# A graph layer and a mixture of experts on one core: open pages first in the tail, and tiles combined beside the rest of the steps

## The chip, the cores and the metric

One core of one Trainium2 chip runs the whole program. The metric is device time in microseconds (us), the median of several executions. The engines are TensorE (PE; PEld is its weight load), VectorE (DVE), ScalarE (ACT), GpSimd (POOL) and SyncE (SP, which here issues DMAs); a DMA is issued from SP, ACT or POOL.

## The reference

```
x = x + relu(sum over edges into n of w_e * (LN(x)[src] @ W[etype]) + LN(x) @ loop_w + h_bias)   # 6250 nodes x 256, 106250 edges
z = LN(x)
logits = z @ gate_w + gate_b                              # 16 experts, the best 2 by softmax over the two
moe = sum over the 2 of share_k * (relu(z @ w1[e] + b1[e]) @ w2[e] + b2[e])   # 256 -> 512 -> 256
x = x + LN(z + moe) * gamma + beta
```

## The kernel before, in words

Nodes are cut into 49 tiles of 128 (`TILES`). The main loop takes one tile a turn. POOL gathers the source rows of its edges (`gather`, indirect DMAs), DVE builds one-hot weights (`hots`), PE sums and multiplies them, DVE adds the residual (`residual`), normalises (`norm2`), picks two experts for each node (`pick`) and gives each (node, expert) pair a place in a page (`place`). POOL scatters the normalised rows to their pages in `disp_d` (`scatter`). A page holds 128 rows of one expert. It is closed when its expert fills it, and closed pages are numbered in the order of closing.

The experts' work is done in `STEPS` = 113 steps, one page each: rows loaded (`xd`) and turned by PE (`turn_rows`), `up` (w1, then `relu` on ACT), `down` (w2), then on DVE the bias b2 is added (`add_b2`) into `yo`, which a DMA stores to `y_d`. The weights of each step are loaded anew into rings of `RING` = 3. Steps 0 to 73 (`MIXED_STEPS` = 74) run inside the main loop, two a turn, with DMAs issued by ACT (`load_rows`, `load_w1`, `load_w2`, `store_y`). `needed_build` says which tile's row of the page list (`moe_t`) a step needs. The tail, steps 74 to 112, has its DMAs on SP. The order there is: the remaining closed pages, then the 16 open (partly filled) pages, then spare steps.

ACT issues in program order. In turn 50 `step(72)` first keeps the turned rows and calls `load_rows(74)`, then `store_y(69)`, `load_w2(72)`, `relu(71)` and `load_w1(74)`; an instruction that waits holds all behind it.

When all steps are stored, POOL gathers each tile's two results from `y_d` (`gather_y`, 98 gathers), and SP loads the residual and the normalised row back from `pair_d` (stored in the loop by `store_pair`). DVE combines tiles in pairs (`mix`, `emit`), with a square root on ACT between them; SP stores each tile. Eight sets of buffers, `E_BUFS`, carry this; they lie in the place of `xnT_all`.

The core of the wait that parts the steps from the combine:
```
for i in range(RING):
    pool.wait_ge(yo_stored[i], 16 * len(range(i, STEPS, RING)))
```

## Time and profile before

| what | value |
|---|---|
| median of 3 runs | 1628.25 us (1628.13 to 1631.71) |
| profiled execution | 1630.43 us, of which the span 1628.6 us |
| busy in the span | PE 1289.7, DVE 858.7, ACT 307.0, POOL 1046.8 us |
| DMA | 371.50 MB, mean 228 GB/s |

All times in rows are counted from the start of the profiled span. Busy time is that of the profiled instructions; operations that overlap on one engine are counted once in a busy time, but each in full in a mean. A share of DMA above 1 means that the packets of 16 engines overlapped in the record.

### The profile page before, as it was taken

How to read it: one execution, taken by the hardware profiler on the slowest of the kernel's cores; microseconds unless marked ns; L12 is line 12 of the kernel's file. 1: busy time of each engine (PE TensorE's matmuls, PEld its weight loads, DVE VectorE, ACT ScalarE, POOL GpSimd, SP SyncE). 2: the span in 40 equal slices, each digit the busy share in tenths (PEclk: the TensorE clock that was granted, in tenths of full speed). 3: DMA queues.
4: the chain of work that ended last, by engine and by line, in shares of the span. 5: the costliest groups of instructions: out<-in, count | busy, mean ns of one | idle time of the engine just before them, and what ended most of it. 6: DMA issues, size and time to landing. Idle time of an engine off the chain costs nothing.

```text
span 1628.6 us, 32676 instructions
## 1 busy us (share of the span) xinstructions
PE 1289.7 (79%) x8412; PEld 1159.9 (71%) x8412; DVE 858.7 (53%) x3792; ACT 307.0 (19%) x907; POOL 1046.8 (64%) x1082
## 2 busy tenths in 40 slices
...
PEclk9898787887889999999999999999999999997555
...
GB/s 133 180 205 132 127 135 124 127 143 130 160 227 256 251 252 257 248 245 236 268 251 260 236 243 257 251 251 254 252 248 226 240 216 389 390 380 249 251 247 194
DMA packets 192309, 371.50 MB, mean 228 GB/s; under 512 B 43842, under 2 KB 117496, under 8 KB 192120
## 3 DMA queue, kind: packets, MB, share of 16 engines
...
q10 hardware_dynamic: 59748, 129.81, 23.3%
...
q8 instruction: 76, 1.25, 0.3%
q14 instruction: 113, 0.93, 0.2%
...
## 4 chain that ended last, share of the span: by engine, by line
POOL 33%; PE 32%; issue 18%; DVE 7%; DVEq 4%; DMA 2%; POOLq 1%; SPq 1%; ACT 1%; ACTq 0%; PEld 0%; PEldq 0%
POOL rows_all L596 25%; PE bank L1482 8%; PE bank L1493 8%; PE bank L1394 5%; PE bank L1438 4%; POOL disp_d L614 3%; POOL xnT_all L636 3%; PE bank L1335 3%; PE bank L1300 2%; POOL rows_r L604 2%; DVEq L383 1%; PE bank L1435 1%; DVE xnT_all L1275 1%; POOLq L383 1%; DMA rows_r<-xn_d,idx_r 1%
## 5 line engine op out<-in xcount | busy, mean ns | idle before, releaser
L596 POOL DMA_INDIRECT rows_all<-xn_d,idx_h x784 | 756.9, 965 | 254.7 <-issue 236.2
L1394 PE MATMUL bank<-hot_all,rows_all 128*128 128x128 f32 x3136 | 404.0, 283 | 30.0 <-DMA rows_all<-xn_d,idx_h 25.7
L1394 PEld LDWEIGHTS bank<-hot_all,rows_all 128*128 128x128 f32 x3136 | 377.4, 195 | 43.2 <-DMA rows_all<-xn_d,idx_h 23.0
L1482 PE MATMUL bank<-xdT,w_all 128*128 128x128 f32 x1808 | 228.0, 281 | 0.0
L1041 DVE SCALAR_TENSOR_TENSOR hot_all<-iota_n,dw_h 128x128 f32<-128x128 f32 x784 | 218.4, 346 | 5.7 <-issue 0.5
L1482 PEld LDWEIGHTS bank<-xdT,w_all 128*128 128x128 f32 x1808 | 219.1, 198 | 0.1
L636 POOL DMA_INDIRECT xnT_all<-y_d,slot_all x98 | 98.0, 1000 | 187.8 <-DMA y_d<-yo 158.3
L1493 PE MATMUL bank<-w_all,hT_all 128*128 128x256 f32 x904 | 214.1, 380 | 0.7 <-DVE yo L1199 0.6
L1438 PE MATMUL bank<-bas,zts 128*128 128x256 f32 x784 | 192.2, 402 | 0.0
L1438 PEld LDWEIGHTS bank<-bas,zts 128*128 128x128 f32 x784 | 162.0, 207 | 25.8
L1493 PEld LDWEIGHTS bank<-w_all,hT_all 128*128 128x128 f32 x904 | 163.6, 191 | 18.4 <-issue 1.2
L765 ACT ACTIVATE hT_all<-bank,w_all 128x128 f32<-128x128 f32 x452 | 129.0, 368 | 188.4 <-PE bank L1482 153.4
L714 ACT COPY zts<-bank 128x512 f32<-128x512 f32 x98 | 52.6, 589 | 472.2 <-PE bank L1394 457.6
L614 POOL DMA_INDIRECT disp_d<-pair,slot_all x98 | 97.3, 993 | 58.9 <-issue 40.2
L1199 DVE TENSOR_TENSOR yo<-bank,w_all 128x256 f32<-128x256 f32 x113 | 47.6, 421 | 136.5 <-PE bank L1493 136.3
L1394 PE MATMUL bank<-hot_r,rows_r 128*128 128x128 f32 x224 | 47.6, 344 | 85.7 <-issue 46.2
L1394 PEld LDWEIGHTS bank<-hot_r,rows_r 128*128 128x128 f32 x224 | 35.4, 226 | 96.8 <-issue 96.8
L1086 DVE TENSOR_TENSOR pair<-bank,hb 128x256 f32<-128x256 f32 x49 | 20.8, 425 | 147.4 <-PE bank L1438 141.8
L1435 PE MATMUL bank<-lw,xnT_all 128*128 128x256 f32 x196 | 64.1, 458 | 15.8 <-ACT zts L714 15.8
L719 ACT ACTIVATE sd_c<-mv_c,eps 128x1 f32<-128x1 f32 x49 | 14.4, 295 | 328.8 <-DVE mv_c L1092 322.2
L1106 DVE TENSOR_TENSOR lg<-bank,gb 128x16 f32<-128x16 f32 x49 | 8.5, 174 | 119.9 <-PE bank L1451 119.9
L604 POOL DMA_INDIRECT rows_r<-xn_d,idx_r x56 | 53.5, 955 | 17.1 <-issue 17.1
...
## 6 DMA issues: line engine op xcount, KB each, us to landing
w_all<-w_in ACTq DMA_DIRECT2D x74, 640.0 KB, 5.8
...
w_all<-w_in SPq DMA_DIRECT2D x39, 640.0 KB, 5.9
...
```

Source lines behind the costliest of these rows:

```text
L596: g.indirect_dma_start(out=rows[k], out_offset=None, in_=xn_d, in_offset=bass.IndirectOffsetOnAxis(ap=idx_h[t % IDX_RING][:, k:k + 1], axi ...
L604: g.indirect_dma_start(out=rows_r[b][:, :], out_offset=None, in_=xn_d, in_offset=bass.IndirectOffsetOnAxis(ap=idx_r[b][:, 0:1], axis=0),). ...
L614: g.indirect_dma_start(out=disp_d, out_offset=bass.IndirectOffsetOnAxis(ap=slot_all[:, 2 * t + k:2 * t + k + 1], axis=0), in_=pair[t % PAI ...
L636: g.indirect_dma_start(out=y_e[i][k], out_offset=None, in_=y_d, in_offset=bass.IndirectOffsetOnAxis(ap=slot_all[:, 2 * t + k:2 * t + k + 1 ...
L714: last = s_.copy(zts[:, h, :], zt[h][:, :])
L765: last = s_.activation(hT[s % RING][:, f, :], h_p[s % 2][:, f * P:(f + 1) * P], ACT.Relu, bias=w1_s[s % RING][:, 2 * FF + f:2 * FF + f + 1])
L1041: return v.scalar_tensor_tensor(to.rearrange("p (b n) -> p b n", b=BASES), span.unsqueeze(1).to_broadcast([P, BASES, SPAN]), dw[:, 0:1], d ...
L1394: last = mm(windowed(h, at), rows_[:, h * P:(h + 1) * P], hot_.rearrange("p (b n) -> p b n", b=BASES), start=start, stop=stop, skip_group_ ...
L1435: mm(sums, xnT_all[:, t, k, :], lw[:, k, :], start=(k == 0), stop=False)
L1438: last = mm(sums, zts[:, h, b * P:(b + 1) * P], bas[:, b, h, :], start=False, stop=(b == BASES - 1 and h == 1))
L1482: last = mm(h_p[s % 2][:, f * P:(f + 1) * P], w1_s[s % RING][:, k * FF + f * P:k * FF + (f + 1) * P], xdT[s % RING][:, k, :], start=(k == ...
L1493: last = mm(y_p[:, 0:D], hT[s % RING][:, f, :], w2_s[s % RING][:, f * D:(f + 1) * D], start=(f == 0), stop=(f == 3))
```

## The change

- **Order of the tail.** Steps 74 to 89 (up to `OPEN_END` = 90) are the 16 open pages; the closed pages from number 74 on follow as steps 90 and up, then spare ones. Step 74 therefore needs the list of the last tile. The list is built one time less (`BUILDS`).
- **Bias.** From step 90 on b2 is a product of a row of ones with one row of b2 on PE, the first of `down`, and ACT copies the result out (`keep_y`). DVE has no part in those steps.
- **Gate of the gathers.** `place` records for each expert and tile the number of a page closed. Pieces beside steps 74, 76 and 78 on DVE (`close_pages`, `last_closings`, `wanted_steps`) make of it, for each tile, the number of stored steps from which all of its pages are there: a maximum over all 16 experts of the page open after that tile. SP counts stored steps in order (`note_stored`), step s-5 at the end of its turn s. POOL loads a tile's number and waits for the count before its two gathers. `y_d` is gone: results go back into `disp_d`.
- **Residual in SBUF.** `residual` writes to `res`, in the place of `xnT_all`; `pair_d`, its stores and loads are gone. The combine uses x + sd * moe in place of z + moe, with eps scaled by sd^2.
- **Combine.** Batches of 7 tiles, 20 pairs of buffers; the root is three Newton steps on DVE from an integer guess; six or seven tiles are stored in one DMA.

```
-E_BUFS = 8
+E_BUFS = 20
+E_TILES = 7
+GUESS = 0x5F3759DF - (1 << 22) - (1 << 31)
...
+BUILDS = [t for t in range(BUILD_FIRST, TILES - 1, 2) if certain(t - 2) < MIXED_STEPS]
 def needed_build(s):
     for i, t in enumerate(BUILDS):
-        if certain(t) > s:
+        if s < MIXED_STEPS and certain(t) > s:
...
+STORED_BEHIND = 2
+SEEN_STORED = MIXED_STEPS - RING - STORED_BEHIND
...
+            def note_stored(n):
+                sp.wait_ge(yo_stored[n % RING], 16 * (n // RING + 1))
+                sp.nop(nofuse=True).then_inc(steps_stored, 1)
...
                 sp.wait_ge(yo_ready, s - RING + 1)
-                if s < STEPS:
+                if s < OPEN_END:
                     sp.dma_start(w2_s[s % RING], w2_cat[bass.ds(expert_of(s), P), :]).then_inc(w2_loaded[s % RING], 16)
-                sp.dma_start(y_d[bass.ds(row_of(s - RING), P), :], yo[s % RING][:, :]).then_inc(yo_stored[s % RING], 16)
+                elif s < STEPS:
+                    sp.dma_start(w2_s[s % RING][:, 0:4 * D], w2_cat[bass.ds(expert_of(s), P), 0:4 * D]
+                                 ).then_inc(w2_loaded[s % RING], 16)
+                    sp.dma_start(w2_s[s % RING][0:1, 4 * D:5 * D], w2_cat[bass.ds(expert_of(s), 1), 4 * D:5 * D]
+                                 ).then_inc(w2_loaded[s % RING], 16)
+                sp.dma_start(disp_d[bass.ds(row_of(s - RING), P), :], yo[s % RING][:, :]).then_inc(yo_stored[s % RING], 16)
                 if s + 2 < STEPS:
                     sp.wait_ge(hT_ready, s)
                     sp.dma_start(w1_s[(s + 2) % RING], w1_cat[bass.ds(expert_of(s + 2), P), :]
                                  ).then_inc(w1_loaded[(s + 2) % RING], 16)
-            sp.wait_ge(agg_done, TILES)
-            sp.wait_ge(pair_stored, 16 * TILES)
-            for t in range(E_BUFS):
-                load_pair(t)
-            for t in range(TILES):
-                i = t % E_BUFS
-                sp.wait_ge(o_ready, t + 1)
-                for at, n in x_rows(t):
-                    sp.dma_start(out[t * P + at:t * P + at + n, :], o_e[i][at:at + n, :]).then_inc(o_stored[i], 16)
-                if t + E_BUFS < TILES:
-                    load_pair(t + E_BUFS)
-            for i in range(E_BUFS):
-                n = sum(len(x_rows(t)) for t in range(i, TILES, E_BUFS))
-                sp.wait_ge(o_stored[i], 16 * n)
+                note_stored(s - RING - STORED_BEHIND)
...
+            for a in range(0, TILES - 1, E_TILES):
+                n = min(E_TILES, TILES - 1 - a)
+                sp.wait_ge(o_ready, a + n)
+                sp.dma_start(out[a * P:(a + n) * P, :].rearrange("(t p) d -> p t d", p=P),
+                             xnT_all[:, a:a + n, :, :].rearrange("p t k n -> p t (k n)")).then_inc(o_stored, 16)
+            sp.wait_ge(o_ready, TILES)
+            for at, n in LAST_PARTS:
+                a = (TILES - 1) * P + at
+                sp.dma_start(out[a:a + n, :], res[TILES - 1][at:at + n, :]).then_inc(o_stored, 16)
...
-                    pool.wait_ge(mixed, t - E_BUFS + 1)
+                    pool.wait_ge(o_ready, t - E_BUFS + 1)
+                stored = pool.value_load(stored_t[0:1, TILES - 1 - t:TILES - t], min_val=1, max_val=STEPS - SEEN_STORED)
+                pool.wait_ge(steps_stored, stored)
+                pool.nop(nofuse=True)
                 for k in range(2):
                     g.indirect_dma_start(
-                        out=y_e[i][k], out_offset=None, in_=y_d,
+                        out=y_e[i][k], out_offset=None, in_=disp_d,
...
-            for i in range(RING):
-                pool.wait_ge(yo_stored[i], 16 * len(range(i, STEPS, RING)))
-            pool.wait_ge(trash_zeroed, 16)
-            pool.wait_ge(slots_ready, TILES)
+            for p in range(ROUNDS):
+                pool.wait_ge(round_free[p], TILES + 1)
+            for k in range(2):
+                pool.wait_ge(sent[k], 16 * TILES)
+            pool.wait_ge(ends_known, 1)
...
+            def keep_y(s):
+                act.wait_ge(mm2_done, s + 1)
+                act.wait_ge(yo_stored[s % RING], 16 * (s // RING))
+                s_.copy(yo[s % RING][:, :], y_p[:, 0:D]).then_inc(yo_ready, 1)
...
+                    v.tensor_tensor(ends_q[:, :, TILES - t], page_new[0:1, :], cross[0:1, :], ALU.mult)
...
+                    v.tensor_copy(moe_t[:, MIXED_STEPS:OPEN_END], word[0:1, :])
+                    v.tensor_copy(moe_t[:, OPEN_END:STEPS],
+                                  sums_p[0:1, ROW_AT + MIXED_STEPS:ROW_AT + STEPS - EXPERTS])
...
+            beside = {MIXED_STEPS: close_pages, MIXED_STEPS + 2: last_closings, MIXED_STEPS + 4: wanted_steps,
+                      MIXED_STEPS + 6: shares}
+            for s in range(MIXED_STEPS - 2, OPEN_END):
+                add_b2(s)
+                if s in beside:
+                    beside[s]()
...
             def mix(tiles):
+                n = len(tiles)
                 dve.drain()
                 for t in tiles:
                     i = t % E_BUFS
+                    dve.wait_ge(y_loaded[i], 32 * (t // E_BUFS + 1))
+                    v.scalar_tensor_tensor(y_e[i][0], y_e[i][0], wt[:, 0, t:t + 1], res[t], ALU.mult, ALU.add)
+                dve.drain()
                 for t in tiles:
                     i = t % E_BUFS
+                    v.scalar_tensor_tensor(y_e[i][0], y_e[i][1], wt[:, 1, t:t + 1], y_e[i][0], ALU.mult, ALU.add)
+                    v.tensor_tensor(res[t], res[t], bet[:, :], ALU.add)
+                dve.drain()
+                for j, t in enumerate(tiles):
+                    v.bn_stats(st_e[:, j, :], y_e[t % E_BUFS][0])
+                dve.drain()
+                for j in range(n):
+                    v.bn_aggr(mv_e[:, j, :], st_e[:, j, :])
+                dve.drain()
+            def root_of(tiles):
+                n, a = len(tiles), tiles[0]
+                h, i, y, u = var_half[:, 0:n], guess_i[:, 0:n], root[:, 0:n], root_a[:, 0:n]
+                v.scalar_tensor_tensor(h, mv_e[:, 0:n, 1], 0.5, eps_half[:, a:a + n], ALU.mult, ALU.add)
+                dve.drain()
+                v.tensor_scalar(i, h.bitcast(I32), 1, None, ALU.arith_shift_right)
+                dve.drain()
+                v.tensor_scalar(y.bitcast(I32), i, -1.0, float(GUESS), ALU.mult, ALU.add)
+                dve.drain()
+                for _ in range(3):
+                    v.tensor_tensor(u, y, y, ALU.mult)
+                    dve.drain()
+                    v.tensor_tensor(u, u, h, ALU.mult)
+                    dve.drain()
+                    v.scalar_tensor_tensor(y, u, -1.5, y, ALU.add, ALU.mult)
+                    dve.drain()
+            def emit(tiles):
+                for j, t in enumerate(tiles):
+                    v.scalar_tensor_tensor(y_e[t % E_BUFS][0], y_e[t % E_BUFS][0], mv_e[:, j, 0:1], gam[:, :],
+                                           ALU.subtract, ALU.mult)
+                root_of(tiles)
+                for j, t in enumerate(tiles):
+                    v.scalar_tensor_tensor(res[t], y_e[t % E_BUFS][0], root[:, j:j + 1], res[t], ALU.mult, ALU.add
                                            ).then_inc(o_ready, 1)
+            for a in range(0, TILES, E_TILES):
+                tiles = range(a, min(a + E_TILES, TILES))
                 mix(tiles)
+                emit(tiles)
...
-                pe.wait_ge(w2_loaded[s % RING], 16 * (s // RING + 1))
+                pe.wait_ge(w2_loaded[s % RING], w2_count(s))
                 if s >= 1:
                     pe.wait_ge(yo_ready, s)
+                behind = s >= OPEN_END
+                if behind:
+                    mm(y_p[:, 0:D], ones[0:1, :], w2_s[s % RING][0:1, 4 * D:5 * D], start=True, stop=False)
                 for f in range(4):
                     last = mm(y_p[:, 0:D], hT[s % RING][:, f, :], w2_s[s % RING][:, f * D:(f + 1) * D],
-                              start=(f == 0), stop=(f == 3))
+                              start=(f == 0 and not behind), stop=(f == 3))
```

What stands in order on POOL at the end of its program before: the scatters of the last three tiles, then all gathers of results (`xnT_all` holds the buffers).
```order
L395 ISA
L387 COMPARE_AND_BRANCH
L614 DMA disp_d<-pair,slot_all 14720x256 x6
L636 DMA xnT_all<-y_d,slot_all 128x256 x98
L110 UNCONDITIONAL_BRANCH
```
And at the same place now.
```order
L643 DMA disp_d<-xn_2,slot_all 14720x256 x2
L643 DMA disp_d<-xn_3,slot_all 14720x256 x2
L643 DMA disp_d<-xn_0,slot_all 14720x256 x2
L664 TENSOR_LOAD stored_t
L664 ISA x2
L668 DMA rows_all<-disp_d,slot_all 128x256 x2
L664 TENSOR_LOAD stored_t
L664 ISA x2
L668 DMA rows_all<-disp_d,slot_all 128x256 x2
```
Each tile's two gathers now stand behind a load of that tile's number (`stored_t`); the wait on the count of steps is taken at the first of the two.

DVE where the tail's sums on `yo` end, before: 41 of them, then tiles in pairs.
```order
L1199 TENSOR_TENSOR yo<-bank,w_all 128x256 x41
L1258 SCALAR_TENSOR_TENSOR xnT_all<-xnT_all,wt 128x256 x2
L1263 SCALAR_TENSOR_TENSOR xnT_all<-xnT_all,wt 128x256 x2
L1266 BN_STATS st_e<-xnT_all 128x6 x2
L1269 BN_AGGR mv_e<-st_e 128x2 x2
L1258 SCALAR_TENSOR_TENSOR xnT_all<-xnT_all,wt 128x256 x2
L1263 SCALAR_TENSOR_TENSOR xnT_all<-xnT_all,wt 128x256 x2
L1266 BN_STATS st_e<-xnT_all 128x6 x2
L1269 BN_AGGR mv_e<-st_e 128x2 x2
L1275 SCALAR_TENSOR_TENSOR xnT_all<-xnT_all,mv_e,gam 128x256
L1277 RECIPROCAL rs_e<-sd_e 128x1
```
Now, at the same place (two of the seven pairs of L1325 and L1326 are shown).
```order
L1227 TENSOR_TENSOR yo<-bank,w_all 128x256 x9
L1321 SCALAR_TENSOR_TENSOR rows_all<-rows_all,wt,xnT_all 128x256 x7
L1325 SCALAR_TENSOR_TENSOR rows_all<-rows_all,wt 128x256
L1326 TENSOR_TENSOR xnT_all<-xnT_all,bet 128x256
L1325 SCALAR_TENSOR_TENSOR rows_all<-rows_all,wt 128x256
L1326 TENSOR_TENSOR xnT_all<-xnT_all,bet 128x256
```
Behind these pairs, the statistics of the batch and the start of its root:
```order
L1329 BN_STATS st_e<-rows_all 128x6 x7
L1332 BN_AGGR mv_e<-st_e 128x2 x7
L1355 SCALAR_TENSOR_TENSOR rows_all<-rows_all,mv_e,gam 128x256 x7
L1339 SCALAR_TENSOR_TENSOR var_half<-mv_e,eps_half 128x7
L1341 TENSOR_SCALAR guess_i<-var_half 128x7
L1343 TENSOR_SCALAR root<-guess_i 128x7
L1346 TENSOR_TENSOR root_a<-root 128x7
L1348 TENSOR_TENSOR root_a<-root_a,var_half 128x7
L1350 SCALAR_TENSOR_TENSOR root<-root_a,root 128x7
```
The last sum on `yo` is that of step 89, and the first batch of seven follows it; between statistics and the last pass stands a chain of twelve operations on 7 columns.

PE for the last steps before, one step each three rows.
```order
L1300 MATMUL bank<-ident,xd 128x128 x2
L1482 MATMUL bank<-xdT,w_all 128x128 x8
L1493 MATMUL bank<-w_all,hT_all 128x256 x4
L1482 MATMUL bank<-xdT,w_all 128x128 x8
L1493 MATMUL bank<-w_all,hT_all 128x256 x8
```
Now:
```order
L1374 MATMUL bank<-ident,xd 128x128 x2
L1556 MATMUL bank<-xdT,w_all 128x128 x8
L1568 MATMUL bank<-w_all,ones 128x256
L1570 MATMUL bank<-w_all,hT_all 128x256 x4
L1556 MATMUL bank<-xdT,w_all 128x128 x8
L1568 MATMUL bank<-w_all,ones 128x256
L1570 MATMUL bank<-w_all,hT_all 128x256 x4
```
One product of 128x256, the bias, stands ahead of the four of w2 in each step from 90 on.

## Rows read from the trace of the kernel before

**Rows 1.** Page part 2, TensorE's granted clock in tenths, 40 slices.
```profile
PEclk9898787887889999999999999999999999997555
```

**Rows 2.** Stretches: us, then busy of PE, PEld, DVE, ACT, POOL, clock, DMA share, GB/s.
```profile
1400.00:1440.00 40.00, 40.00 (x282) 37.34 (x281) 4.67 (x11) 15.77 (x53) 0.00 (x0) 1.00 1.03 390
1520.00:1560.00 40.00, 0.00 (x0) 0.00 (x0) 34.79 (x104) 3.36 (x14) 30.55 (x32) 0.50 0.75 240
```

**Rows 3.** Waits, 1487 to 1628: who waited for whom, us, times, longest.
```profile
POOL xnT_all L636 <- DMA y_d<-yo: 158.3, 1, 158.3
```

**Rows 4.** Chain that ended last, from 1330 on, shares by line.
```profile
by line: PE bank L1482 23.3%; PE bank L1493 23.3%; POOL xnT_all L636 15.7%; issue 8.0%; DVE xnT_all L1275 4.2%; PE bank L1300 3.0%; DVE xnT_all L1283 2.4%; DVE xnT_all L1263 2.4%; DVE st_e L1266 2.0%; DVEq L1260 1.9%; DVE xnT_all L1258 1.8%
```

**Rows 5.** DVE in time: start us, us, line, operation, [idle before].
```profile
1397.13 0.42 DVE L1199 TENSOR_TENSOR yo<-bank,w_all 128x256 f32<-128x256 f32 x1 [3.31 <-PE bank L1493]
1400.86 0.42 DVE L1199 TENSOR_TENSOR yo<-bank,w_all 128x256 f32<-128x256 f32 x1 [3.31 <-PE bank L1493]
1485.37 0.42 DVE L1199 TENSOR_TENSOR yo<-bank,w_all 128x256 f32<-128x256 f32 x1 [2.15 <-PE bank L1493]
```

**Rows 6.** DVE and POOL in time at the first gathers of y.
```profile
1495.72 0.48 DVE L1258 SCALAR_TENSOR_TENSOR xnT_all<-xnT_all,wt 128x256 f32<-128x256 f32 x1 [9.93 <-DMA xnT_all<-y_d,slot_all]
...
1488.34 0.99 POOL L636 DMA_INDIRECT xnT_all<-y_d,slot_all  x1 [158.29 <-DMA y_d<-yo]
1489.63 0.96 POOL L636 DMA_INDIRECT xnT_all<-y_d,slot_all  x1 [0.30 <-issue]
```

**Rows 7.** DVE in time at the end.
```profile
1616.22 0.88 DVE L1258 SCALAR_TENSOR_TENSOR xnT_all<-xnT_all,wt 128x256 f32<-128x256 f32 x2 [0.16 <-issue]
...
1618.13 0.75 DVE L1266 BATCH_NORM_STATS2 st_e<-xnT_all 128x6 f32<-128x256 f32 x2
1618.96 0.25 DVE L1269 BATCH_NORM_AGGREGATE mv_e<-st_e 128x2 f32<-128x6 f32 x2
...
1621.43 0.48 DVE L1258 SCALAR_TENSOR_TENSOR xnT_all<-xnT_all,wt 128x256 f32<-128x256 f32 x1 [0.16 <-issue]
...
1622.55 0.43 DVE L1266 BATCH_NORM_STATS2 st_e<-xnT_all 128x6 f32<-128x256 f32 x1
...
1625.84 0.48 DVE L1283 SCALAR_TENSOR_TENSOR xnT_all<-xnT_all,rs_e 128x256 f32<-128x256 f32 x1
```

**Rows 8.** POOL's gathers by line, 1495 to 1620: busy, mean ns, idle.
```profile
L636 POOL DMA_INDIRECT xnT_all<-y_d,slot_all x93 | 93.2, 1002 | 28.3 <-issue 28.3
```

**Rows 9.** POOL in time, middle of the main loop, across two tiles.
```profile
706.95 0.94 POOL L604 DMA_INDIRECT rows_r<-xn_d,idx_r  x1 [0.30 <-issue]
708.20 0.95 POOL L596 DMA_INDIRECT rows_all<-xn_d,idx_h  x1 [0.30 <-issue]
```

**Rows 10.** DVE by line, 1300 to 1345.
```profile
L1102 DVE TENSOR_TENSOR pair<-pair,bet 128x256 f32<-128x256 f32 x1 | 0.4, 426 | 0.1
```

**Rows 11.** SP in time: the w1 load of turn 94.
```profile
1411.71 0.33 SPq L541 DMA_DIRECT2D w_all<-w_in  x1
```

**Rows 12.** All engines in time, end of the loop and start of the tail.
```profile
1323.42 0.34 ACTq L748 DMA_DIRECT2D xd<-disp_d  x1
...
1329.08 0.97 POOL L614 DMA_INDIRECT disp_d<-pair,slot_all  x1 [0.31 <-issue]
...
1334.18 1.89 PE L1493 MATMUL bank<-w_all,hT_all 128*128 128x256 f32 x8
```

**Rows 13.** DMA of the tail (1360 to 1480) and of the end (1500 on), us to landing.
```profile
q1 hardware_dynamic: 18510, 46.68, 101.6%
...
w_all<-w_in SPq DMA_DIRECT2D x32, 640.0 KB, 5.9
...
xnT_all<-y_d,slot_all POOLq DMA_INDIRECT x89, 3.4
```

**Rows 14.** DVE in time, two dependent small operations.
```profile
1327.83 0.17 DVE L1180 TENSOR_TENSOR q<-q,spare 128x1 f32<-128x1 f32 x1
1328.07 0.16 DVE L1182 TENSOR_TENSOR q<-q,add_q 128x1 f32<-128x1 f32 x1
```

More of the change, by code:

```diff
@@ L68 @@
 BUILD_FIRST = 7
-BUILDS = [t for t in range(BUILD_FIRST, TILES - 1, 2)]
 W1_COLS = 2 * FF + 4
@@ L101, in steps_at, with w2_count @@
     return 2 * (t - MIX_FROM), 2 * (t - MIX_FROM) + 1
-MIXED_STEPS = 2 * (TILES + 2 - MIX_FROM)
+STORED_BEHIND = 2
+SEEN_STORED = MIXED_STEPS - RING - STORED_BEHIND
+def w2_count(s):
+    return 16 * (s // RING + 1) + 16 * len([n for n in range(s % RING, s + 1, RING) if n >= OPEN_END])
 def build(nc, x, src, dst, etype, eweight, basis, comp, loop_w, h_bias, gate_w, gate_b, w1_cat, w2_cat,
@@ L206, in build @@
         x_c = [sb(f"x_c{i}", [P, D]) for i in range(2)]
-        pair = [sb(f"pair{i}", [P, 2, D]) for i in range(PAIRS)]
+        xn2 = [sb(f"xn2_{i}", [P, D]) for i in range(PAIRS)]
         st_c = sb("st_c", [P, 6])
         mv_c = sb("mv_c", [P, 2])
-        sd_c = sb("sd_c", [P, 1])
+        sd_all = sb("sd_all", [P, TILES])
         rs_c = sb("rs_c", [P, 1])
@@ L263, in build @@
         wden = sb("wden", [P, TILES])
-        st_e = [sb(f"st_e{i}", [P, 6]) for i in range(E_BUFS)]
-        mv_e = [sb(f"mv_e{i}", [P, 2]) for i in range(E_BUFS)]
-        sd_e = [sb(f"sd_e{i}", [P, 1]) for i in range(E_BUFS)]
-        rs_e = [sb(f"rs_e{i}", [P, 1]) for i in range(E_BUFS)]
+        eps_half = sb("eps_half", [P, TILES])
+        st_e = sb("st_e", [P, E_TILES, 6])
+        mv_e = sb("mv_e", [P, E_TILES, 2])
+        var_half = sb("var_half", [P, E_TILES])
+        guess_i = sb("guess_i", [P, E_TILES], I32)
+        root = sb("root", [P, E_TILES])
+        root_a = sb("root_a", [P, E_TILES])
+        ends_q = sb("ends_q", [1, EXPERTS, TILES])
+        stored_t = sb("stored_t", [1, TILES], I32)
         rows = [rows_all[:, k, :] for k in range(HEAD)]
@@ L525, in _ @@
             sp.wait_ge(moe_ready, len(BUILDS))
+            for n in range(SEEN_STORED - RING + 1, SEEN_STORED):
+                sp.wait_ge(yo_stored[n % RING], 16 * (n // RING + 1))
             for s in range(MIXED_STEPS, STEPS + RING):
@@ L616, in scatter @@
                             ap=slot_all[:, 2 * t + k:2 * t + k + 1], axis=0),
-                        in_=pair[t % PAIRS][:, 1, :], in_offset=None).then_inc(sent[k], 16)
+                        in_=xn2[t % PAIRS][:, :], in_offset=None).then_inc(sent[k], 16)
             for t in range(TILES):
@@ L718, in finish_std @@
                 act.wait_ge(var2_ready, t + 1)
-                s_.activation(sd_c[:, :], mv_c[:, 1:2], ACT.Sqrt, bias=eps[:, :]).then_inc(std2_ready, 1)
+                s_.activation(sd_all[:, t:t + 1], mv_c[:, 1:2], ACT.Sqrt, bias=eps[:, :]).then_inc(std2_ready, 1)
             def finish_turn(t):
@@ L806, in _ @@
             s_.activation(wt[:, 1, :], gap[:, :], ACT.Exp).then_inc(exp_done, 1)
-            s_.activation(sd_e[0][:, :], eps[:, :], ACT.Sqrt)
-            for s in range(MIXED_STEPS, STEPS + 1):
+            for s in range(MIXED_STEPS, STEPS + 2):
                 if s < STEPS:
                     keep_rows(s)
-                relu(s - 1)
-            for t in range(TILES):
-                act.wait_ge(mixed, t + 1)
-                s_.activation(sd_e[t % E_BUFS][:, :], mv_e[t % E_BUFS][:, 1:2], ACT.Sqrt, bias=eps[:, :]
-                              ).then_inc(std3_ready, 1)
+                if s <= STEPS:
+                    relu(s - 1)
+                if s - 2 >= OPEN_END:
+                    keep_y(s - 2)
         @block.vector
@@ L1094, in norm2 @@
             def norm2(t):
-                pr = pair[t % PAIRS]
                 dve.wait_ge(std2_ready, t + 1)
-                v.reciprocal(rs_c[:, :], sd_c[:, :])
+                v.reciprocal(rs_c[:, :], sd_all[:, t:t + 1])
                 dve.drain()
-                v.tensor_scalar(pr[:, 1, :], pr[:, 0, :], mv_c[:, 0:1], rs_c[:, :], ALU.subtract, ALU.mult
+                if t >= PAIRS:
+                    for k in range(2):
+                        dve.wait_ge(sent[k], 16 * (t - PAIRS + 1))
+                v.tensor_scalar(xn2[t % PAIRS][:, :], res[t], mv_c[:, 0:1], rs_c[:, :], ALU.subtract, ALU.mult
                                 ).then_inc(xn2_ready, 1)
-                dve.drain()
-                v.tensor_tensor(pr[:, 0, :], pr[:, 0, :], bet[:, :], ALU.add).then_inc(pair_ready, 1)
             def pick(t):
```

139 lines of the change are left out of this document (60 added, 79 removed).

## Prediction, made before the change was timed

> **What bounds the kernel now.** I read the slices of the page first. TensorE's clock row falls to 5 tenths for the last three to four slices [rows 1]: the kernel ends with some 140 us in which TensorE has nothing to do. Two stretches side by side show the two regimes [rows 2]: at 1400 to 1440 PE is busy all 40 us at full clock, DVE 4.7 and POOL 0; at 1520 to 1560 PE is at 0, DVE 34.8, POOL 30.6. The waits of the end name the seam between them: POOL waits 158.3 us for the stores of `y_d` before its first gather [rows 3]. The chain of waits from 1330 on is 47% PE products of the steps and 16% gathers, then DVE passes [rows 4].
>
> The expert steps themselves run on PE alone: the sum on `yo` of step 88 starts at 1397.13, of step 89 at 1400.86, of step 112, the last, at 1485.37 [rows 5]: 3.73 us a step. After the last one the gathers start at 1488.34 and DVE combines from 1495.72 [rows 6]. From there DVE sets the pace: one pair of tiles starts at 1616.22 and the next at 1621.43, 5.21 us a pair, 2.6 a tile [rows 7]; 49 tiles make 128 us, and the last row starts at 1625.84, 2.3 us (from its end) before the span's end [rows 7]. POOL, at 1.00 us a gather and 0.30 between two, needs 2.6 us a tile as well [rows 8]: the two are level. The main loop before 1300 is paced by POOL's gathers, also 1.25 us apart even across a tile boundary with its table load [rows 9].
>
> **What the change removes.** Nothing in the main loop is worth counting: a pair store, a wait on it and the `+bet` pass (0.43 us of DVE a tile, [rows 10]) go, but POOL's back-to-back gathers cover them [rows 9]. If that cover were gone, the `+bet` pass would be worth at most 49 x 0.5 = 25 us; I take 0. The same cover hides the added `ends_q` product (0.1 us a tile). What counts is when the combine may begin.
>
> **When the gate opens.** A gather of tile t waits until the counted steps cover the last page that tile may have rows in, taken over all 16 experts. Counting the fixed inputs through the reference's formulas gives 92 closed pages, and experts 7, 13 and 15 with no row at all or (experts 0, 1, 3, 6, 8, 9, 10 too) fewer than 128, which never close a page. Expert 15 is the last open page, step 89; so every tile, the first too, waits for step 89. Tiles from 36 on wait for step 92, from 38 for 102, from 43 for 106, from 47 for 107. The early gathers do not start with the tail but behind its sixteenth step.
>
> The count runs late besides: SP notes step s-5 at the end of its turn s, so step 89 is noted in turn 94, behind the w1 load of that turn. Before, this load was issued at 1411.71 + 0.34 [rows 11]. Two things push it back. (a) The seam from the loop to the tail. ACT's load of the rows of step 74 was issued at 1323.42 [rows 12], since page 74 was certain early. Now step 74 is an open page: the load waits for the last tile's scatter, whose second half starts at 1329.08 [rows 12] and lands some 3.4 us later (as the gathers do, [rows 13]), at 1332.5. It heads ACT's queue: behind it are the store of y 69, the w2 load of step 72, its relu and the w1 load of 74. The w2 load follows about 1 us later, 1333.5, and lands 5.9 us on [rows 13], 1339.4; the down product of step 72 began at 1334.18 [rows 12]. So +5 us (between 0, if all were prefetched far enough, and 9, the whole shift of the load). (b) From step 90 on the bias is a product of its own: 1.89 us for the 8 records of a down product [rows 12] make 0.24 each, two passes 0.45 us, for steps 90 and 91: +0.9. The DVE pieces beside steps 74 to 80 fit in its idle 3.3 us a step and are free; uncovered they would be some 10 us in all. First gather: 1412.05 + 5.0 + 0.9 + 0.3 = 1418.3.
>
> **The combine.** DVE per batch of 7. Two scaled passes in a row take 0.88, one alone 0.48, so each further one 0.40; statistics 0.75 for two, 0.43 for one, so 0.32; aggregates 0.25 for two, 0.08 a further one [rows 7]. An unscaled pass is 0.43 alone [rows 10], 0.34 behind another. First pass 7 x 0.40 + 0.08 = 2.9; second with `+bet` 7 x 0.74 + 0.08 = 5.3; statistics 2.35; aggregates 0.65; subtraction 2.8; last pass 2.9; gaps 0.3: 17.2 us. The root replaces ACT's square root: 12 dependent tiny operations. Two of such in a row start 0.24 us apart (1327.83, 1328.07, [rows 14]): 2.9 us. Batch: 20.0 us, 2.9 a tile; more than the 2.6 now. So 7 batches are 140 us, where 128 stood.
>
> Tile 6's second gather starts 13 x 1.30 = 16.9 us behind the first, 1435.2, and lands by 1440.2: I take 5 us, between the median of 3.4 [rows 13] and the 6.1 from the second gather at 1489.63 to DVE's start at 1495.72 [rows 6]. First batch done at 1440.2 + 0.5 + 17.1 = 1457.8; six more: 1577.8. The last store now carries six tiles (768 KB) in one DMA, issued 0.4 us earlier; bounds 2.3 (the end now) and 5.9 (a 640 KB load), taken 5, as it is nearest to the load. Span 1577.8 - 0.4 + 5 = 1582.4, against 1628.6: -46.2 us. The profiled execution took 1630.43 with span 1628.6; the runs' median is 1628.25, so 1628.25 - 46.2 = 1582.
>
> **What hides the rest.** POOL needs 18.2 us a batch, DVE 20.0, and 20 buffers keep one batch of lead, so POOL stays just ahead. The steps' late pages: step 107 is noted when 109 is done, 20 steps behind 89. At 3.73 + 0.45 us that is about 1490, and the last batch starts at 1558: 3.4 us more a step would be hidden. DMA is what gets full: the tail's queue is at 101.6% for 46.68 MB in 120 us [rows 13], 390 GB/s, 1.44 MB a step. A later step moves 1.31 MB, and gathers add 131 KB per 1.3 us, 101 GB/s. If 390 is the ceiling, steps stretch from 4.18 to 1.31 MB / 289 GB/s = 4.5 us, hidden. By the Trainium skill (DMA: Bandwidth & Descriptors, "Queues, rings and completion order") each DMA engine takes turns between the queues it has work for, a packet at a time. By that rule the gathers are not starved by the weight queue, and the slowing falls on the steps; no stretch before the change has both queues this full, so the trace cannot confirm it.
>
> **Rivals.**
> 1. POOL becomes the pace. For it: it is level with DVE now, and each tile adds a table load, a register wait and a nop. Against: across the loop's table load the gap stays 0.30 [rows 9]. With 0.2 us more a gather (crowded DMA, DVE nearly always busy) 98 x 1.5 = 147: 1418.3 + 147 + 5 + 17.6 + 4.6 = 1592.5. With each gather held by a DVE pass (0.48), 98 x 1.78 = 174: 1620. In the stretch with DVE 87% busy a gather took 1.00 [rows 8] against 0.95 in the loop's rows [rows 9], so that is far off. The Trainium skill (SBUF — State Buffer, "Who interferes with whom") has VectorE and GpSimd share a port pair under an exclusive lock, in certain forms of operation; full blocking would be the 1620, which the 1.00 does not bear out.
> 2. PE falls to the lower clock as crowded DMA opens gaps in the steps (the row is 7 to 8 tenths in the first, less dense part, [rows 1]). At half the clock a step is 8.4 us: 1406 + 20 x 8.4 = 1574 before step 107 is noted, then 10 for the last gathers and 22 for the rest: 1606. Against: PE had no gap in the tail at a share of 1.03 [rows 2].
> 3. Slower: the gathers get no turn while the weight queue is full and land only when the steps end, 1485.4 + 5 + 23 x 0.45 = 1501. Then 140 + 7 us: 1648. It decides from the point where tile 6 lands 46 us late, 1486 in place of 1440. Nothing shows such a starvation: with the DMA share at 0.75 [rows 2] gathers landed in 3.4.
> 4. Better by a little: the seam costs nothing and tiles land in 3.4: 1582 - 6.6 = 1575; with DVE overlapping more, 1568.
> 5. The late gate does not hold (a step count met earlier): the first gather would start near 1366 and DVE at step 89, batch 0 done at 1406 + 20, end 1551. The counts above speak against it.
>
> **Numbers.** My forecast (1574 to 1592) 0.66; POOL pace (1592 to 1620) 0.14; lower clock 0.06; slower 0.05; a little better 0.07; early gate 0.02. The range 1570 to 1604 leaves out about 1.5 in 10. About 0.3% (5 us) is what a measurement of this kernel can tell from none: faster 0.94, within 0.01, slower 0.05.
>
> **What would show it.** First gather at 1418 (right) or about 1366 (rival 5); the first steps of the tail 5 us late; seven batches of 20 us without waits of DVE after the first; POOL idle on `o_ready` now and then (else rival 1); steps from 90 on 4.2 to 4.6 us apart at full clock (else rival 2); the last store landing about 5 us after the last pass. What would make it wrong: a gather landing far above 5 us, or a root far from 2.9.

## The result, and the profile after

The changed kernel takes **1588.26 us** (median of 4 runs, 1586.05 to 1590.36), the kernel before beside it 1629.46 (4 runs, 1628.13 to 1631.71): a ratio of **0.9746, 95% interval 0.9727 to 0.9764**. The forecast was 1582, with a range of 1570 to 1604. The profiled execution is the fastest of the four (1586.05 us, span 1584.2).

The page's head, the clock row and the DMA row, 40 slices of 39.6 us:
```profile
span 1584.2 us, 32848 instructions
...
PE 1308.1 (83%) x8457; PEld 1169.1 (74%) x8457; DVE 853.5 (54%) x3858; ACT 296.9 (19%) x879; POOL 1048.2 (66%) x1082
...
PEclk9898878888789999999999999999999999999955
DMA  4564444344467777777787787777777775999961
```
No engine does much less work than before (PE 1289.7, DVE 858.7, POOL 1046.8). Gone is half of the stretch in which TensorE has nothing to do: two slices at 5 tenths stand where [rows 1] has three to four. The stretches that answer to [rows 2] show the overlap (us, then busy of PE, PEld, DVE, ACT, POOL, clock, DMA share, GB/s):
```profile
1400.00:1440.00 40.00, 40.00 (x251) 34.08 (x250) 3.76 (x8) 15.59 (x53) 16.72 (x18) 1.00 0.99 356
1440.00:1480.00 40.00, 40.00 (x249) 33.76 (x248) 36.72 (x120) 15.69 (x53) 31.16 (x30) 1.00 1.03 388
1480.00:1520.00 40.00, 26.89 (x156) 21.99 (x155) 37.40 (x122) 9.79 (x33) 30.86 (x31) 0.89 0.88 309
1520.00:1560.00 40.00, 0.00 (x0) 0.00 (x0) 37.05 (x122) 0.00 (x0) 22.69 (x22) 0.50 0.43 131
```
At 1440 to 1480 PE is busy all 40 us, DVE 36.7, POOL 31.2 and the DMA engines are full. Before, 4.7 of DVE and nothing of POOL stood beside the steps.

The waits from 1380 on, which answer to [rows 3] (who waited for whom: us, times, longest):
```profile
POOL rows_all L668 <- SPq L530: 92.2, 4, 91.3
...
DVE rows_all L1321 <- DMA rows_all<-disp_d,slot_all: 32.6, 7, 20.2
```
POOL's 158 us at the seam are 91 now. DVE waits for DMA seven times, all in its first batch, and for no gather after it. GpSimd is ahead of it, and never short of a buffer: from 1418.1 to 1549.1 its 98 gathers follow each other with gaps of 0.30 to 0.31 us.

DVE in time, the first pass on the first and on the seventh tile of batch one, the start of batch two, and the end, which answers to [rows 6, 7]:
```profile
1425.02 0.48 DVE L1321 SCALAR_TENSOR_TENSOR rows_all<-rows_all,wt,xnT_all 128x256 f32<-128x256 f32 x1 [20.21 <-DMA rows_all<-disp_d,slot_all]
...
1440.33 0.49 DVE L1321 SCALAR_TENSOR_TENSOR rows_all<-rows_all,wt,xnT_all 128x256 f32<-128x256 f32 x1 [1.81 <-DMA rows_all<-disp_d,slot_all]
...
1458.52 0.48 DVE L1321 SCALAR_TENSOR_TENSOR rows_all<-rows_all,wt,xnT_all 128x256 f32<-128x256 f32 x1
...
1579.31 0.48 DVE L1359 SCALAR_TENSOR_TENSOR xnT_all<-hot_all,root,xnT_all 128x256 f32<-128x256 f32 x1
```
From 1458.52 to the end of the last pass at 1579.79 are six batches, 20.2 us each.

### The profile page after: what moved, and what is told of

The parts are those of the page before. It is cut to its first block, busy times and chain, and to the rows that moved or that the text cites. A ratio compares the mean times of both kernels' runs of the same rounds, so it can differ in the third digit from the quotient of the medians.

```text
span 1584.2 us, 32848 instructions
## 1 busy us (share of the span) xinstructions
PE 1308.1 (83%) x8457; PEld 1169.1 (74%) x8457; DVE 853.5 (54%) x3858; ACT 296.9 (19%) x879; POOL 1048.2 (66%) x1082
## 3 DMA queue, kind: packets, MB, share of 16 engines
q1 hardware_dynamic: 74978, 87.82, 16.3%
## 4 chain that ended last, share of the span: by engine, by line
PE 38%; POOL 22%; issue 15%; DVE 13%; DVEq 5%; DMA 3%; SPq 2%; POOLq 1%; ACT 1%; ACTq 0%; PEld 0%; PEldq 0%
POOL rows_all L623 18%; PE bank L1556 8%; PE bank L1468 8%; PE bank L1570 8%; PE bank L1512 7%; PE bank L1409 3%; DVEq L403 2%; POOL disp_d L643 2%; PE bank L1374 2%; PE bank L1509 2%; DMA rows_r<-xn_d,idx_r 2%; POOL rows_r L631 1%; DVE xnT_all L1359 1%; DVE st_e L1329 1%; DVE xnT_all L1326 1%
## 5 line engine op out<-in xcount | busy, mean ns | idle before, releaser
L1570 PE MATMUL bank<-w_all,hT_all 128*128 128x256 f32 x904 | 218.1, 384 | 5.0 <-ACT hT_all L793 5.0
L643 POOL DMA_INDIRECT disp_d<-xn,slot_all x98 | 97.4, 994 | 57.8 <-issue 39.2
L668 POOL DMA_INDIRECT rows_all<-disp_d,slot_all x48 | 48.9, 1018 | 105.6 <-SPq L530 92.2
L1111 DVE TENSOR_TENSOR xnT_all<-bank,hb 128x256 f32<-128x256 f32 x49 | 20.8, 424 | 141.9 <-PE bank L1512 141.9
L752 ACT ACTIVATE sd_all<-mv_c,eps 128x1 f32<-128x1 f32 x49 | 14.4, 295 | 328.7 <-DVE mv_c L1117 316.4
L1227 DVE TENSOR_TENSOR yo<-bank,w_all 128x256 f32<-128x256 f32 x90 | 37.9, 421 | 64.9 <-PE bank L1570 64.7
```

Of the source, the lines that this page charges most:

```text
L643: g.indirect_dma_start(out=disp_d, out_offset=bass.IndirectOffsetOnAxis(ap=slot_all[:, 2 * t + k:2 * t + k + 1], axis=0), in_=xn2[t % PAIR ...
L668: g.indirect_dma_start(out=y_e[i][k], out_offset=None, in_=disp_d, in_offset=bass.IndirectOffsetOnAxis(ap=slot_all[:, 2 * t + k:2 * t + k ...
L1570: last = mm(y_p[:, 0:D], hT[s % RING][:, f, :], w2_s[s % RING][:, f * D:(f + 1) * D], start=(f == 0 and not behind), stop=(f == 3))
```

## The experiments

Three marks in a profile part the kernel: S, the second half of the last scatter in the main loop, G, the first gather of results, and the span's end. The same loop ended anywhere from 1325.6 to 1331.4 in these profiles, so stretches are counted from S or from G.

| kernel | median us | ratio to before, 95% | S | G - S | end - G |
|---|---|---|---|---|---|
| before | 1629.46 | 1 | 1329.1 | 159.3 | 140.3 |
| changed | 1588.26 | 0.9746 (0.9727 to 0.9764) | 1325.8 | 92.3 | 166.1 |
| changed, again | 1588.63 | 0.9736 (0.9721 to 0.9751) | 1329.7 | 91.7 | 165.6 |
| one gate for all | 1678.99 | 1.0291 (1.0275 to 1.0306) | 1331.1 | 183.7 | 162.5 |
| empty experts out | 1566.31 | 0.9610 (0.9597 to 0.9623) | 1325.6 | 72.0 | 165.6 |
| seam | 1585.79 | 0.9730 (0.9716 to 0.9744) | 1327.2 | 90.8 | 165.3 |
| two Newton steps | 1583.23 | 0.9709 (0.9696 to 0.9722) | 1330.5 | 91.6 | 159.3 |
| count a step earlier | 1588.47 | 0.9739 (0.9722 to 0.9756) | 1330.2 | 91.3 | 166.2 |
| no bias product | 1588.10 | 0.9755 (0.9719 to 0.9791) | 1331.1 | 89.9 | 165.8 |
| four together | 1559.74 | 0.9563 (0.9545 to 0.9582) | 1327.7 | 67.5 | 161.1 |
| three together | 1563.55 | 0.9586 (0.9572 to 0.9600) | 1330.8 | 69.2 | 161.6 |
| three, batches of 3, 6, 8 ... | 1564.02 | 0.9588 (0.9575 to 0.9602) | 1331.4 | 69.7 | 160.3 |

The kernel before had medians of 1630.97, 1630.64 and 1631.51 beside the later groups; ratios are to those.

**One gate for all tiles.** The number for each tile is that of the last step.
```
-                v.tensor_scalar(stored_t[:, :], row_a[:, :], float(1 - EXPERTS - SEEN_STORED), 1.0, ALU.add, ALU.max)
+                v.memset(stored_t[:, :], STEPS - SEEN_STORED)
```


> The changed kernel, but every tile waits for all 113 steps stored (44 counted ones), as before the change. Theory (the gain is the overlap of the combine with the steps after 89; the combine alone is slower than before, 20.3 us a batch of seven against 18.2): first gather at about 1511, first tile of the batch landing fast as the queues are empty, last tile of batch one 20 us later at 1531, 17.7 for its rest, six batches of 20.3 and 4.4 for the last store: span about 1675, 5.8% longer than the changed kernel and 3% longer than the kernel before. Rival (the gain comes from the cheaper combine and the pair stores and loads left out): it stays below the kernel before, 1600 to 1620.

1678.99 us, 91 more than the changed kernel and 48 more than before. The span is 1677.3 against 1628.6: G - S grew by 24.5 us against before, end - G by 22.2, S by 2.0. Its waits over the same lines:
```profile
POOL rows_all L668 <- SPq L530: 182.8, 1, 182.8
DVE rows_all L1321 <- DMA rows_all<-disp_d,slot_all: 121.8, 7, 109.6
```
So the overlap is the whole gain, worth 91 us; everything else in the change together costs 48, in about equal parts in the steps (seam and bias) and in the combine (20 us a batch on DVE where two tiles took 5.2, and 14 landings before the first batch can go on).

**Empty experts out of the gate.** An expert without any row has no page that a tile needs. Its entry at the last tile is set to zero, if its count is.
```
+                v.tensor_copy(count_f[:, :], cnt_i[0:1, :])
+                dve.drain()
+                v.scalar_tensor_tensor(ends_q[:, :, 0], count_f[:, :], 0.5, ends_q[:, :, 0], ALU.is_ge, ALU.mult)
```


> The changed kernel, but experts without any row are left out of the maximum that gates the gathers; the last open page that counts is then that of expert 10, step 84, in place of expert 15, step 89. Theory (the wait for step 89 sets the first gather, and DVE's seven batches follow): first gather five steps of 3.73 us and the longer ones behind them earlier, about 1418 - 20 = 1398, while DVE is not free before the sum of step 89 at 1404.8; the first batch ends at about 1420 + 18 = 1438 in place of 1458, and all ends 20 us earlier, ratio to the changed kernel 0.987. Rival (POOL or the crowded DMA set the pace, DVE waits): less than 8 us, with new waits of DVE on gathers in the later batches.

1566.31 us, ratio 0.9610 against 0.9746: 22 us (20 to 21 from S to the end in the profiles). POOL's first gather:
```profile
1397.51 0.99 POOL L669 DMA_INDIRECT rows_all<-disp_d,slot_all  x1 [70.99 <-SPq L531]
```
G - S is 20.3 us shorter than in the changed kernel's first profile and end - G the same: what is taken from the gate arrives whole at the end. The next bound shows in DVE: its first pass starts at 1405.11, 1.0 us behind the start of the sum of step 89 (1404.10), which stands ahead of it in DVE's program. A gate still earlier would find DVE at its sums.

**Seam.** For step 74 alone the load of rows stands behind the relu.
```
-                load_rows(s + 2)
+                if s + 2 != MIXED_STEPS:
+                    load_rows(s + 2)
...
+                if s + 2 == MIXED_STEPS:
+                    load_rows(s + 2)
```


> The changed kernel, but ACT issues the row load of step 74 behind the weight load and the relu of its turn, not ahead of them. Theory (this load at the head of ACT's queue costs the steps 6 to 7 us at the seam): relu of step 71 at about 1321 instead of 1330.5, the sum of step 72 some 4 us earlier, and first gather and end 4 us earlier (1584.2 to 1580 in the span). Rival (the rows of step 74 are themselves late, since the last scatter lands at 1329, and the queue behind them does not matter): step 74 turns its rows when they land, and the end moves less than 1.5 us.

1585.79 us; the intervals overlap with those of the changed kernel, G - S is 1.0 to 1.5 us shorter. The sums of steps 71, 72 and 73 on DVE here:
```profile
1329.87 0.42 DVE L1231 TENSOR_TENSOR yo<-bank,w_all 128x256 f32<-128x256 f32 x1 [3.39 <-PE bank L1574]
1338.55 0.42 DVE L1231 TENSOR_TENSOR yo<-bank,w_all 128x256 f32<-128x256 f32 x1 [8.26 <-PE bank L1574]
1344.48 0.42 DVE L1231 TENSOR_TENSOR yo<-bank,w_all 128x256 f32<-128x256 f32 x1 [5.50 <-PE bank L1574]
```
Counted from S they stand at 2.7, 11.4 and 17.3; in the changed kernel at 9.7, 14.2 and 17.9 (1335.51, 1339.98, 1343.71). The sum of step 71 comes 7 us sooner, that of 73 only 0.6. What holds the steps now shows on PE, where the rows of step 74 are turned ahead of the down product of step 72:
```profile
1332.90 0.44 PE L1378 MATMUL bank<-ident,xd 128*128 128x128 f32 x2 [3.06 <-DMA xd<-disp_d]
```
PE stands idle for 3.1 us until these rows land, since their load still waits for the last scatter, as the rival says. The up and down products behind the gap take 2.56 and 2.99 us in place of 1.95 and 1.89, and the down product of step 73 waits 1.4 us more. That the load of step 74 held up step 71 is shown; that moving it cures the seam is refuted: it frees the relu, not the rows.

**Two Newton steps** in place of three; from this guess the root comes out with the other sign.
```
-                for _ in range(3):
+                for _ in range(2):
```


> The changed kernel with two Newton steps in the root in place of three: three operations of 0.24 us less a batch. Theory (DVE sets the pace through all seven batches): 7 x 0.73 = 5.1 us less, batches of 19.5 us. Rival (POOL's gathers, at 1.3 us each 18.2 a batch, or their landing hold DVE up): under 2 us, the rest appears as waits of DVE on gathers.

1583.23 us, 5 less than the changed kernel; end - G is 6.3 to 6.8 us shorter. The last passes of batches one and four start at 1458.00 and 1516.15, 19.4 us a batch against 20.3. Three operations of 0.24 us come off DVE seven times, 5.1 us; a batch is 0.9 us shorter, somewhat more than these three, and nothing of it is lost in waits: DVE is the pace.

**Count a step earlier.** `STORED_BEHIND` = 1 in place of 2: SP waits for a younger store.

> The changed kernel, but SP notes step s-4 at the end of its turn s, not s-5. Theory (the late count is a part of the wait for the first gather): first gather one of the longer steps earlier, -4.5 us, and the same at the end, batches unchanged at 20.3 us. Rival (SP now waits for a store issued only one turn before and stands in the way of its own loads): the steps stretch beyond 3.73 and 4.55 us and most of the gain is lost.

1588.47 us against 1588.63 for the changed kernel in the same group. From the sum of step 89 to G are 11.6 us in place of 13.7, but the sums before it are no longer 3.73 us apart:
```profile
1402.02 0.42 DVE L1227 TENSOR_TENSOR yo<-bank,w_all 128x256 f32<-128x256 f32 x1 [3.31 <-PE bank L1570]
1406.15 0.42 DVE L1227 TENSOR_TENSOR yo<-bank,w_all 128x256 f32<-128x256 f32 x1 [3.71 <-PE bank L1570]
1409.89 0.42 DVE L1227 TENSOR_TENSOR yo<-bank,w_all 128x256 f32<-128x256 f32 x1 [3.31 <-PE bank L1570]
```
Between 1380 and 1425 SP waits 6.9 us in seven waits for the stores of `yo`, where the changed kernel has no such wait, and the next step's loads stand behind them. From S to the sum of step 89 it takes 79.7 us, in the changed kernel 78.6 and 78.0. Of the 4.5 us expected the gate gives 2.1, and 1.2 to 1.7 of these are lost in the steps ahead of it; the time shows no gain.

**No bias product.** b2 is left out of steps 90 and up.
```
-                behind = s >= OPEN_END
+                behind = False
```


> The changed kernel with the bias product of the steps from 90 on left out, so their output lacks b2. Theory (the product costs 0.82 us a step, 4.55 for 3.73, but only the three steps ahead of the first note lie on the path): steps of 3.73 us again, first gather 2.5 us earlier against the last scatter, end 2 to 3 us earlier. Rival A (the steps are longer because of the gathers' traffic): they stay at 4.5. Rival B (the length of the steps sets the end): 19 us earlier.

1588.10 us, the same. Copies of steps on ACT, of the changed kernel and then of this one:
```profile
1408.94 0.37 ACT L805 COPY yo<-bank 128x256 f32<-128x256 f32 x1 [1.41 <-PE bank L1570]
1413.50 0.37 ACT L805 COPY yo<-bank 128x256 f32<-128x256 f32 x1 [1.41 <-PE bank L1570]
```
```profile
1412.64 0.37 ACT L805 COPY yo<-bank 128x256 f32<-128x256 f32 x1 [0.59 <-PE bank L1570]
1416.37 0.37 ACT L805 COPY yo<-bank 128x256 f32<-128x256 f32 x1 [0.59 <-PE bank L1570]
```
4.55 us a step against 3.73: the product costs 0.82 us. Once the gathers run beside the steps, the kernel without the product slows down too. Its copies, then the stretch 1460 to 1500:
```profile
1431.31 0.37 ACT L805 COPY yo<-bank 128x256 f32<-128x256 f32 x1 [0.59 <-PE bank L1570]
...
1499.19 0.37 ACT L805 COPY yo<-bank 128x256 f32<-128x256 f32 x1 [0.59 <-PE bank L1570]
```
```profile
1460.00:1500.00 40.00, 34.99 (x231) 30.02 (x230) 37.40 (x122) 16.59 (x53) 31.16 (x30) 1.00 1.03 393
```
Fifteen steps in 67.9 us are 4.5 us each, with PE idle for 5 us of 40 and a DMA share of 1.03. What PE waits for there is the rows of the step (`xd`): 7.7 us in 13 waits from 1440 to 1500. There the transfers set the step. Two steps with it lie ahead of G, and the stretch from the sum of step 89 to G is 1.6 us shorter without. The other 21 are hidden, by the transfers and by DVE's longer combine. The 1.6 us lie within this measurement's interval, which is wide because one of the four executions took 1599.81 us.

**Four together**: empty experts out, seam, two Newton steps started from a constant that gives the right sign, and the earlier count.

> Together: empty experts out of the maximum, row load of step 74 behind the relu, two Newton steps (from a positive guess), count one step earlier. If the waits lie one behind another: against the changed kernel -20.9 (empty experts), -1.5 to -2.4 (seam), -5 (root) and -4.1 (count, at a step of 3.73 and a little) sum to -32, a span near 1552. If DVE's last sum at step 89 (1404) already holds the first batch, the count gives nothing more: 1556.

1559.74 us, ratio 0.9563: 29 us below the changed kernel, 71 below before, and the best kernel of the study. G - S and end - G are 24.2 and 4.6 us shorter than in the changed kernel's second profile. The profiled span, 1556.3, is the second of the two figures, in which the count gives nothing; *three together* tests that.

**The changed kernel again**, beside the three before.

> The changed kernel itself once more, beside the others. All theories: the ratio to the kernel before as measured first, 0.974 to 0.976. Its main loop, measured to the second half of the last scatter, may lie anywhere from 1325 to 1331, as that of all kernels so far, whose loops are the same.

1588.63 us. Its S is 3.9 us later than in the first profile and its G - S and end - G agree to 0.6.

**Three together** (without the earlier count).

> The kernel of e7_all_four without the count one step earlier (the gate leaves empty experts out, the first loads behind the tail's seam stand behind the relu, two Newton steps that start from the right constant). Theory that the earlier count buys nothing, since the step's own store then ends the wait later and slows the steps: the end stands 229 to 231 us behind the second half of the last scatter (e7: 228.6), the time is within 0.2% of e7's 1559.7, and the stretch from the sum of step 89 to the first gather is back to what the changed kernel has. Rival, that the earlier count was worth a step: 4 us slower than e7, 1563 to 1564.

1563.55 us, ratio 0.9586. The end stands 230.8 us behind S against 228.6: inside the band of the theory, yet the time lies where the rival puts it. The two intervals overlap (0.9545 to 0.9582, 0.9572 to 0.9600). G - S differs by 1.7 us. What the earlier count is worth here, 0 to 4 us, stays open; the profiles say about 2.

**Other batch sizes.**
```
+SIZES = (3, 6, 8, 8, 8, 8, 8)
...
-            for a in range(0, TILES, E_TILES):
-                tiles = range(a, min(a + E_TILES, TILES))
+            for a, n in zip(STARTS, SIZES):
+                tiles = range(a, a + n)
```


> e9_three with the 49 tiles combined in batches of 3, 6 and five times 8 in place of seven times 7. Theory that VectorE sets the pace from its first full batch on and stands idle only because the first batch waits for the landings of 14 gathers: a first batch of 3 puts VectorE to work some 8 us behind the first gather, and the whole is about 8 us shorter than e9_three, 1551 to 1554. Rival, that GpSimd's gathers (98 by 1.3 us, with a landing of 5 us and a last batch of 8 behind them) or the landings behind the weight loads set the pace: then the idle time only moves into later batches, and the gain is under 2 us.

1564.02 us, no gain. Waits of DVE in *three together* and then here:
```profile
DVE rows_all L1329 <- DMA rows_all<-disp_d,slot_all: 13.2, 8, 2.8
```
```profile
DVE rows_all L1331 <- DMA rows_all<-disp_d,slot_all: 6.3, 4, 2.6
...
DVE dw_all L1331 <- DMA dw_all<-disp_d,slot_all: 3.3, 2, 2.3
DVE hot_all L1331 <- DMA hot_all<-disp_d,slot_all: 1.9, 1, 1.9
```
13.2 us and 11.5: the idle time moved into batches two and three, as the rival says. A batch begins with the first passes of all its tiles, so DVE asks for tile 16 when only nine tiles are finished, and that is again ahead of the landings. The theory, that only the first batch waits, fell. I had also overlooked that without the empty experts the first batch overlaps the sums up to step 89, so that only 13 us of idle time were left to take.

## Why the prediction held, and where its terms were off

The working was right in its structure. The median was forecast at 1582 and is 1588.3: a gain of 41 us where 46 stood. Against the profiled span the sum is 1.8 us short (1582.4 against 1584.2), but that hides larger misses of opposite sign.

| term | predicted | profile after | off |
|---|---|---|---|
| end of the main loop (S) | as before, 1329.1 | 1325.8 | -3.3 |
| S to the sum of step 89 | 71.8 + 5.0 = 76.8 | 78.6 | +1.8 |
| that sum to the first gather | 12.4 | 13.7 | +1.3 |
| first gather to the end of batch one | 39.5 | 40.4 | +0.9 |
| six more batches | 120.0 | 121.3 | +1.3 |
| end of the last pass to the span's end | 4.6 | 4.4 | -0.2 |

**Main loop, counted at 0.** The profile has it 3.3 us shorter, but no effect of the change is shown by that: with the same loop S was 1329.7 in the second profile and up to 1331.4 in others, and the 1329.1 of before lies inside this band. With S at 1329.1 the span would be 1587.5 (the second profile has 1587.1), so the terms behind S were 5 us short, as the median says too.

**Gate behind step 89: right.** POOL waits 91.3 us and the first gather starts at 1418.11, 13.7 us behind the sum of step 89 (1404.39). That this meets the forecast of 1418.3 is chance: the loop's 3.3 us stand against the two misses below. Without the empty experts, whose last is expert 15, the gate fell by 20.3 us, which is five steps of 3.73 and the two bias products (0.82 each) that then stand behind it. The later gates, up to step 107, cost nothing, as the working had it: POOL's other three waits for the count are 0.3 us each, its ordinary gap. Rival 5, an early gate, is refuted by the same row.

**Seam, 5 us: mis-sized.** ACT in time, the two loads of rows and the relu between them, and PE:
```profile
1325.81 0.97 POOL L643 DMA_INDIRECT disp_d<-xn,slot_all  x1 [0.30 <-issue]
1329.06 0.34 ACTq L776 DMA_DIRECT2D xd<-disp_d  x1
...
1330.50 1.14 ACT L793 ACTIVATE hT_all<-bank,w_all 128x128 f32<-128x128 f32 x4 [11.25 <-issue]
...
1331.69 3.78 PE L1570 MATMUL bank<-w_all,hT_all 128*128 128x256 f32 x8 [4.96 <-ACT hT_all L793]
```
The load does wait for the last scatter (3.3 us behind its issue, 3.4 forecast), and what is held is the next relu, so PE stands idle for 5.0 us. I let the w2 load of step 72 carry the delay; the row shows the relu behind the store carrying it first. The product behind the gap then takes 3.78 us in place of 1.89: the stretch 1330 to 1335 has a granted clock of 0.51, the lower of the two levels.
```profile
1330.00:1335.00 5.00, 3.31 (x8) 2.69 (x9) 0.00 (x0) 2.00 (x7) 0.00 (x0) 0.51 0.86 244
```
That is 1.9 us that the forecast did not have. Against S, the sum of step 89 came 6.8 us late. Moving the load alone did not mend it, since then the rows themselves come too late (*seam*).

**Bias, 0.45 us a step: mis-sized.** It is 0.82. PE in time, step 91:
```profile
1408.96 1.95 PE L1556 MATMUL bank<-xdT,w_all 128*128 128x128 f32 x16
1410.84 0.69 PE L1568 MATMUL bank<-w_all,ones 1*128 1x256 f32 x2
1411.47 1.99 PE L1570 MATMUL bank<-w_all,hT_all 128*128 128x256 f32 x8
```
0.63 us pass from the start of the bias to that of w2, where two full records would make 0.48. Against *no bias product* the product ahead of it and the one behind it take 0.1 us more each, and that makes the 0.82. A product of one row costs no less than a full one, and here more; why is not settled. On the path that is +0.7 us of the +1.3.

**DMA, steps stretched to 4.5 us: the right figure, hidden by another.** The changed kernel's steps are 4.55 apart from the first on, before any gather runs, with PE busy all 40 us at full clock: the product sets that. The transfers' own limit stands right under it and shows only where the product is away (*no bias product*: 3.73 before the gathers, 4.5 beside them). The slowing fell on the steps: the gathers stand 1.38 us apart there, against 1.36 in *one gate for all*, beside empty weight queues.

**Landing of tile 6, 5 us: 0.9 short.** Its second gather starts at 1434.39, 16.3 us behind the first (16.9 forecast), and DVE starts on it at 1440.33, 5.9 us later. The rest of the batch took 18.2 in place of 17.6. Transfers of 1420 to 1480 and then of 1520 to the end (last column: median us from issue to landing):
```profile
rows_all<-disp_d,slot_all POOLq DMA_INDIRECT x22, 5.6
dw_all<-disp_d,slot_all POOLq DMA_INDIRECT x16, 5.9
```
```profile
rows_all<-disp_d,slot_all POOLq DMA_INDIRECT x16, 2.9
```
A gather lands 3 us later beside the full weight queue, but the gathers follow each other no more slowly for it. Rival 3, starvation, is refuted. By the Trainium skill (DMA: Bandwidth & Descriptors, "Queues, rings and completion order") a DMA engine takes its queues in turn, packet by packet. The trace agrees as far as it goes: at a share of 1.03 both queues move, and gathers land in 5.9 us; the turns themselves stand in no row.

**Batch, 20.0 us: 0.2 short.** The root in batch one, its second operation to its fifth:
```profile
1452.28 0.17 DVE L1341 TENSOR_SCALAR guess_i<-var_half 128x7 int32<-128x7 int32 x1
1452.53 0.42 DVE L1343 TENSOR_SCALAR root<-guess_i 128x7 int32<-128x7 int32 x1
1453.02 0.17 DVE L1346 TENSOR_TENSOR root_a<-root 128x7 f32<-128x7 f32 x1
1453.62 0.17 DVE L1348 TENSOR_TENSOR root_a<-root_a,var_half 128x7 f32<-128x7 f32 x1 [0.43 <-issue]
```
Two of its twelve steps take 0.49 and 0.60 us, the others 0.24: 3.5 in place of 2.9. In the next five batches the root takes 3.2, a little more than the whole miss, and in the last 2.9. That DVE is the pace is shown by *two Newton steps*.

**Rival 1, POOL as the pace**, is refuted for the changed kernel. Its first gathers on POOL:
```profile
1418.11 0.99 POOL L668 DMA_INDIRECT rows_all<-disp_d,slot_all  x1 [91.32 <-SPq L530]
1419.40 0.96 POOL L668 DMA_INDIRECT rows_all<-disp_d,slot_all  x1 [0.30 <-issue]
1420.66 0.95 POOL L668 DMA_INDIRECT rows_all<-disp_d,slot_all  x1 [0.30 <-issue]
```
The gap is 0.30 across the tile's load of its number too, as in [rows 9]. Its 0.2 us more a gather did not come: with DVE busy 37 of 40 us the 30 gathers keep POOL busy 31.2 us, 1.04 each, and all 98 take 131 us, 1.34 each with the gap. The sign that I had set against this rival, POOL idle on `o_ready` now and then, did not show, since the 20 pairs of buffers were always enough; DVE, which waits for no gather after batch one, and *two Newton steps* decide it. **Rival 2, the lower clock**, is refuted by the stretches: 1.00 until the steps run out. Rival 4, a little better, did not come about either; both of its conditions (free seam, landing in 3.4) failed.

## What to carry to other kernels

Find the largest wait between two phases, and ask what value opens it and for which input: here it was a maximum that counted pages which hold nothing, 20 to 22 us for three more lines. Price a dependent chain of tiny operations by its spacing in the trace and by how often it runs on the pacing engine, and do not price a product by its rows: that of one row would be 0.48 us by its two records, and cost 0.82. Where a stretch is limited by landings, another batch size can just move the idle time, as it did here.

## What the runs showed beyond that

- After 5.0 us without work a down product took 3.78 us in place of 1.89, at a granted clock of 0.51, half; a loading order that leaves such a gap is charged twice.
- Gathers beside a full weight queue landed in 5.6 to 5.9 us, and in 2.8 to 3.0 where it was empty (*one gate for all*, 60 gathers).
- The pace of the gathers went with VectorE's work, not with that of the queues. While VectorE stood idle they took 0.95 us each, beside full queues (1418 to 1438) as beside empty ones (*one gate for all*, 1514 to 1530); while it combined, 1.05 and 1.06. That VectorE is the cause is the nearest reading, not tested by itself.
- The main loop, unchanged, ended over a band of 5.8 us in the profiles (1325.6 to 1331.4). A difference of 3 us in a span is read from its stretches, not from its end.
